# Expert results added straight into the output tensor, and the token stage's loads moved into the program's first part

**Profile.** One profiled execution on the slowest core, in us unless ns is written; L12 is line 12 of the kernel. 1 busy time (PEld: TensorE's weight loads), 2 busy tenths in 40 slices (PEclk: granted clock), 3 DMA queues, 4 the chain that ended last, 5 costly groups with the idle time before them and its releaser, 6 DMA issues. The chain is left out here.

```text
span 1398.6 us, 19465 instructions
## 1 busy us (share of the span) xinstructions
PE 1229.4 (88%) x7230; PEld 859.8 (61%) x7230; DVE 730.1 (52%) x1848; ACT 514.3 (37%) x1135; POOL 263.5 (19%) x256
## 2 busy tenths in 40 slices
PE   5888789999999999999989898975499999999990
PEld 3565455555556564646735454543389999999990
DVE  2776654646565565647424555445245555464620
ACT  1123224343343434343234443521254536354520
POOL 2300010201011111101110022323112223232331
PEclk9889669999999999999989999976699999999995
DMA  3155000003000300000070010101234453435224
GB/s 79 36 135 155 0 1 1 1 1 110 1 1 1 110 1 1 1 1 1 1 293 12 12 46 35 54 35 57 70 96 87 91 113 67 111 70 137 25 26 108
DMA packets 57725, 76.41 MB, mean 55 GB/s; under 512 B 11360, under 2 KB 51552, under 8 KB 57056
## 3 DMA queue, kind: packets, MB, share of 16 engines
q1 hardware_dynamic: 44080, 57.94, 13.9%
q0 software_dynamic: 11904, 15.31, 6.5%
q10 hardware_dynamic: 1648, 1.90, 0.5%
HBM read 49.62 MB, written 28.66 MB: 56 GB/s over the span
## 5 line engine op out<-in xcount | busy, mean ns | idle before, releaser
L1976 POOL DMA_INDIRECT mixed_rows<-shared,token_of x64 | 105.1, 1643 | 290.9 <-DMA mixed_rows<-shared,token_of 195.8
L1100 DVE TENSOR_REDUCE neg_max<-banks 128x8 f32<-128x1024 f32 x64 | 78.3, 1223 | 133.8 <-PE banks L723 129.6
L2016 PE MATMUL banks<-w_proj_hi,gelu_hi 128*120 128x256 f32 x512 | 144.2, 282 | 1.4 <-DVE shared L2070 1.4
L2016 PE MATMUL banks<-w_proj_hi,gelu_lo 128*120 128x256 f32 x512 | 143.2, 280 | 0.0
L2016 PE MATMUL banks<-w_proj_lo,gelu_hi 128*120 128x256 f32 x512 | 142.8, 279 | 0.0
L2051 ACT ACTIVATE hidden<-banks 128x480 f32<-128x480 f32 x128 | 71.6, 559 | 167.0 <-issue 159.1
L2104 DVE TENSOR_TENSOR gelu_lo<-hidden,gelu_hi 128x480 fp32r<-128x480 f32 x128 | 84.3, 659 | 88.3 <-ACT gelu_hi L2053 88.3
L995 ACT ACTIVATE probsT<-banks 128x512 f32<-128x512 f32 x128 | 69.5, 594 | 153.9 <-PE banks L749 153.9
L821 PE MATMUL banks<-h1T,w 128*128 128x512 f32 x224 | 103.9, 606 | 3.9 <-ACT h1T L999 3.4
L832 PE MATMUL banks<-w,ff1T 128*128 128x256 f32 x448 | 106.2, 385 | 0.0
L2001 PE MATMUL banks<-x_expertT_hi,w_fc_hi 128*128 128x480 f32 x256 | 98.5, 385 | 5.4 <-issue 5.4
(11 more groups left out here) (261 smaller groups left out, 2284.5 us busy)
## 6 DMA issues: line engine op xcount, KB each, us to landing
w<-in_L_txt_W SPq DMA_DIRECT2D x8, 1024.0 KB, 8.4
w_raw<-in_L_ffn_c_fc SPq DMA_DIRECT2D x8, 1024.0 KB, 6.7
w_raw<-in_L_ffn_c_proj SPq DMA_DIRECT2D x8, 1024.0 KB, 8.0
dispatched<-zero_rows SPq DMA_DIRECT2D x4, 1950.0 KB, 17.8
shared<-dispatched SPq DMA_DIRECT2D x16, 487.5 KB, 4.7
mixed_rows<-hidden SPq DMA_DIRECT2D x24, 128.0 KB, 1.8
tok_x<-in_x SPq DMA_DIRECT2D x8, 256.0 KB, 3.6
out<-mixed_rows SPq DMA_DIRECT2D x2, 768.0 KB, 8.3
```

Of the source, the lines that this page charges most:

```text
L1100: ch.link(nc.vector.tensor_reduce(out=NM[:], in_=ps[:, BA:BA + 2, :].rearrange("p b (i l) -> p (b i) l", i=4), op=ALU.max, axis=AX.X, nega ...
L1976: pool.indirect_dma_start(out=s["acc"], out_offset=bass.IndirectOffsetOnAxis(ap=TI[:, n % RING, t:t + 1], axis=0), in_=YO[:, n % 2, t, :], ...
L2016: last = nc.tensor.matmul(ps[0:CT, 5 + t % 2, 0:D], GH[x][:, h, m, t * CT:(t + 1) * CT], PJ[e % 2][y][:, m, :], start=((m, x, y) == (0, 0, ...
```

**Timings so far.**

| what | before |
|---|---|
| median of 3 runs (lowest to highest) | 1400.01 us (1396.55 to 1400.26) |
| profiled execution: its own time | 1400.52 us |
| profiled execution: its span in the trace | 1398.6 us |
| TensorE (PE) busy in the span | 1229.4 us (88%) |
| VectorE (DVE) busy | 730.1 us (52%) |
| ScalarE (ACT) busy | 514.3 us (37%) |
| GpSimd (POOL) busy | 263.5 us (19%) |
| PE busy, 0 to 5.3 us and 5.3 to 16.3 us | 0 us and 1.63 us |
| PE busy, 1376 to 1398.6 us | 0 us |

**Reference program.**

```python
h = tok(x, ...)                          # q, k, v; exp(w_bias * mask) mixes rows; out_w; layernorm
h = concatenate([h, txt(x_txt, ...)], axis=1)   # 4 transformer layers on the text rows
h = h + attn(layernorm(h), ...)
h = h + moe(layernorm(h), w_g, c_fc, c_proj)    # the last line is what the end of the kernel computes
# moe: out[token] = sum over its (at most two) experts of weight * (gelu(row @ c_fc[e]) @ c_proj[e])
```

**Patch.** The internal tensor `mixed_rows` is dropped: the output tensor itself is declared with 3072 + 128 rows of 256 and takes its place, as the target of the middle stage's row stores and of the scatter-adds. The four copies at the end and their semaphore go; SyncE still waits for all scatter-adds. The host returns the first 3072 rows. In the first part SyncE now issues the three weight loads, the constants and the first image, ScalarE issues the bias matrix, its mask, the four small biases and the ids, and GpSimd sets the row of ones; their tiles are allocated ahead of the stage for that. Three loads (`tok_outw`, two of `tok_gb`) get a semaphore of their own, `to_load`, which the first output projection and VectorE wait for; the first projection waits for the four small biases alone.

```diff
-        s["acc"] = nc.dram_tensor("mixed_rows", [N + P, D], F32, kind="Internal").ap()
+        s["acc"] = out
 ...
             @blk.sync
             def _(sp):
+                for i, n in enumerate(("L0_tok_Wq_w", "L0_tok_Wk_w", "L0_tok_Wv_w")):
+                    sp.dma_start(ti["wraw"][:, i, :], a[n]).then_inc(tg["tw_load"], 16)
                 sp.dma_start(K[:], a["const"]).then_inc(k_ld, 16)
+                sp.dma_start(ti["X1"][0:F, 0, :], a["x"][0].rearrange("c l h -> c (l h)")).then_inc(tg["x_loaded0"], 16)
                 lift(sp, 0)
             @blk.scalar
             def _(act):
+                act.dma_start(ti["wb"][:], a["L0_tok_w_bias"].rearrange("(c p) s -> p c s", p=P)).then_inc(tg["tm_load"], 16)
+                act.dma_start(ti["msk"][:], a["L0_tok_local_mask"].rearrange("(c p) s -> p c s", p=P)).then_inc(tg["tm_load"], 16)
+                for i, n in enumerate(("L0_tok_Wq_b", "L0_tok_Wk_b", "L0_tok_Wv_b")):
+                    act.dma_start(ti["WT"][F:F + 1, :, i * F:(i + 1) * F], a[n].rearrange("(o h n) -> o h n", o=1, h=1).to_broadcast([1, HT, F])).then_inc(tg["tb_load"], 16)
+                act.dma_start(ti["WT"][F:F + 1, :, 3 * F:], a["L0_tok_out_b"].rearrange("(o h n) -> o h n", o=1, n=F)).then_inc(tg["tb_load"], 16)
                 act.dma_start(s["ids"][0][:], ...)
                 lift(act, 1)
             @blk.gpsimd
             def _(pool):
+                pool.memset(ti["X1"][F:F + 1, :, :], 1.0).then_inc(tg["tw_ready"], 1)
                 lift(pool, 3)
 ...
 # tok_phase, SyncE: the loads above are gone from here
             batch_in(1)
-            sp.dma_start(ow[:], ...).then_inc(g["tb_load"], 16)      # and both of tok_gb
+            sp.dma_start(ow[:], ...).then_inc(g["to_load"], 16)
 # TensorE
             def out_project(t, tt):
+                if (t, tt) == (0, 0):
+                    pe.wait_ge(g["to_load"], START + 16 * 3)
 ...
-            pe.wait_ge(g["tb_load"], START + 16 * 7)
+            pe.wait_ge(g["tb_load"], START + 16 * 4)
 # VectorE, ahead of the loop over images
-            dve.wait_ge(g["tb_load"], START + 16 * 7)
+            dve.wait_ge(g["to_load"], START + 16 * 3)
 # expert_phase, SyncE (and ScalarE likewise)
             for h in range(2):
                 sp.wait_ge(g[f"sw_added{h}"], 16 * E * TH)
-            for i in range(2):
-                sp.dma_start(out[i * (N // 4):(i + 1) * (N // 4), :], s["acc"][i * (N // 4):(i + 1) * (N // 4), :]).then_inc(g["out_stored"], 16)
-            sp.wait_ge(g["out_stored"], START + 16 * 4)
 # kernel
-    out = nc.dram_tensor("out", (B, TPB * P, D), F32, kind="ExternalOutput").ap()
+    out = nc.dram_tensor("out", (N + P, D), F32, kind="ExternalOutput").ap()
-    return r.results[0]["out"]
+    return r.results[0]["out"][:N].reshape(B, TPB * P, D)
```

More of the change, by code:

```diff
@@ L109, in lift @@
                 eng.sem_inc(x, START)
[L110 to L134, removed]
         txt_mem, expert_mem = ExitStack(), ExitStack()
@@ L163, in program @@
                               NMP=shared(txt_mem, "shift_parts", [P, 4, 32], BF16))
+        tok_mem = ExitStack()
+        ti = dict(wraw=shared(tok_mem, "tok_wraw", [F, 3, F], F32), WT=shared(tok_mem, "tok_wt", [F + 1, HT, 4 * F], F32), wb=shared(tok_mem, "tok_wbias", [P, 2, L_TOK], F32),
+                  msk=shared(tok_mem, "tok_mask", [P, 2, L_TOK // 4], I32), X1=shared(tok_mem, "tok_x", [F + 1, 2, L_TOK * HT], F32))
+        s["tok_in"] = ti
+        tg = dict(built)[tok_phase]
+        blk = nc.Block()
@@ new lines, in program, with _ @@
+        with blk:
+            @blk.sync
+            def _(sp):
+                for i, n in enumerate(("L0_tok_Wq_w", "L0_tok_Wk_w", "L0_tok_Wv_w")):
+                    sp.dma_start(ti["wraw"][:, i, :], a[n]).then_inc(tg["tw_load"], 16)
+                sp.dma_start(K[:], a["const"]).then_inc(k_ld, 16)
+                sp.dma_start(ti["X1"][0:F, 0, :], a["x"][0].rearrange("c l h -> c (l h)")).then_inc(tg["x_loaded0"], 16)
+                lift(sp, 0)
+            @blk.scalar
+            def _(act):
+                act.dma_start(ti["wb"][:], a["L0_tok_w_bias"].rearrange("(c p) s -> p c s", p=P)).then_inc(tg["tm_load"], 16)
[3 more added lines that the diff above has]
+                act.dma_start(ti["WT"][F:F + 1, :, 3 * F:], a["L0_tok_out_b"].rearrange("(o h n) -> o h n", o=1, n=F)).then_inc(tg["tb_load"], 16)
+                act.dma_start(s["ids"][0][:], a["x_txt"].rearrange("b n -> n b"), allow_slow_non_contiguous=True).then_inc(dict(built)[txt_phase]["ids_loaded"], 16)
+                lift(act, 1)
+            @blk.vector
+            def _(dve):
+                lift(dve, 2)
+            @blk.gpsimd
+            def _(pool):
+                pool.memset(ti["X1"][F:F + 1, :, :], 1.0).then_inc(tg["tw_ready"], 1)
+                lift(pool, 3)
+            @blk.tensor
+            def _(pe):
+                lift(pe, 4)
@@ L164, in program @@
         for f, made in built:
+            s[f.__name__] = made
+        for f, made in built:
+            if f is txt_phase:
+                tok_mem.close()
             if f is mid_phase:
@@ L230, in tok_phase @@
     if made is None:
-        names = ["tw_load", "tb_load", "tm_load", "tw_mask", "tw_exp", "tw_tr", "tw_ready", "x_loaded0", "x_loaded1", "proj_done", "tokact_done", "ekv_done",
+        names = ["tw_load", "tb_load", "to_load", "tm_load", "tw_mask", "tw_exp", "tw_tr", "tw_ready", "x_loaded0", "x_loaded1", "proj_done", "tokact_done", "ekv_done",
                  "mix_done", "y_done", "yt_tr", "yt_done", "o_done", "tvar_done", "trstd_done", "tok_out",
@@ L236, in tok_phase @@
     nc, a, K, ident, Hs, ps, sb = s["nc"], s["a"], s["K"], s["ident"], s["Hs"], s["ps"], s["sb"]
[L237 to L240, removed]
+    wraw, WT, wb, msk, X1 = (s["tok_in"][x] for x in ("wraw", "WT", "wb", "msk", "X1"))
     ewT = sb("tok_ewT", [P, 2, L_TOK])
@@ L243, in tok_phase @@
     gb = sb("tok_gb", [P, 2, D])
-    X1 = sb("tok_x", [F + 1, 2, L_TOK * HT])
     EK = sb("tok_ek", [P, 2, 2, 2 * D])
@@ L271, in batch_in @@
                 sp.dma_start(X1[0:F, t % 2, :], x[t]).then_inc(g[f"x_loaded{t % 2}"], 16)
[L273 to L278, removed]
             batch_in(1)
-            sp.dma_start(ow[:], a["L0_tok_out_w"].rearrange("(c p) n -> p c n", p=P)).then_inc(g["tb_load"], 16)
-            sp.dma_start(gb[:, 0, :], a["L0_tok_ln_g"].partition_broadcast(P)).then_inc(g["tb_load"], 16)
-            sp.dma_start(gb[:, 1, :], a["L0_tok_ln_b"].partition_broadcast(P)).then_inc(g["tb_load"], 16)
+            sp.dma_start(ow[:], a["L0_tok_out_w"].rearrange("(c p) n -> p c n", p=P)).then_inc(g["to_load"], 16)
+            sp.dma_start(gb[:, 0, :], a["L0_tok_ln_g"].partition_broadcast(P)).then_inc(g["to_load"], 16)
+            sp.dma_start(gb[:, 1, :], a["L0_tok_ln_b"].partition_broadcast(P)).then_inc(g["to_load"], 16)
             for t in range(2, B):
@@ L290, in _ @@
         def _(pool):
-            pool.memset(X1[F:F + 1, :, :], 1.0).then_inc(g["tw_ready"], 1)
             pool.wait_ge(s["consts_loaded"], 16)
@@ L445, in columns_out @@
                 nc.scalar.activation(YT[:, tt, :, :].rearrange("p c n -> p (c n)"), ps[:, 6, 0:D], ACT.Copy).then_inc(g["yt_done"], 1)
-            act.dma_start(wb[:], a["L0_tok_w_bias"].rearrange("(c p) s -> p c s", p=P)).then_inc(g["tm_load"], 16)
-            act.dma_start(msk[:], a["L0_tok_local_mask"].rearrange("(c p) s -> p c s", p=P)).then_inc(g["tm_load"], 16)
             act.wait_ge(g["tw_mask"], START + 1)
@@ L1898, in expert_phase @@
         names = ["ew_loaded0", "ew_loaded1", "xe_loaded0", "xe_loaded1", "xe_tr", "xt_hi", "xt_done", "fc_mm", "w_split0", "w_split1",
-                 "fc_hi", "fc_lo", "pj_hi", "pj_lo", "gelu_done", "g_hi", "g_split", "down_mm", "meta_eq", "meta_done", "ye_done", "sw_added0", "sw_added1", "out_stored"]
+                 "fc_hi", "fc_lo", "pj_hi", "pj_lo", "gelu_done", "g_hi", "g_split", "down_mm", "meta_eq", "meta_done", "ye_done", "sw_added0", "sw_added1"]
         return {n: sem(n) for n in names}
@@ L1959, in _ @@
             weights_raw(E - 1, 1)
-            out = s["out"].rearrange("b t d -> (b t) d")
             for h in range(2):
                 sp.wait_ge(g[f"sw_added{h}"], 16 * E * TH)
-            for i in range(2):
-                sp.dma_start(out[i * (N // 4):(i + 1) * (N // 4), :], s["acc"][i * (N // 4):(i + 1) * (N // 4), :]).then_inc(g["out_stored"], 16)
-            sp.wait_ge(g["out_stored"], START + 16 * 4)
         @blk.gpsimd
@@ L2055, in _ @@
                         weight_hi(n, m // 2)
[L2056 to L2060, removed]
         @blk.vector
```

**Outcome.** Faster: a run takes 1.1% less time than it did.

| | before | after |
|---|---|---|
| median (lowest to highest), 6 runs each | 1401.2 us (1396.55 to 1402.9) | 1385.08 us (1384.1 to 1386.77) |
| ratio, 95% interval | 1 | 0.9891 (0.9874 to 0.9907) |
| profiled execution: span | 1398.6 us | 1384.5 us |
| first projection starts | 16.28 us | 11.47 us |
| last scatter-add issued | 1382.38 us | 1377.79 us |

The kernel is faster by 1.1%. In the two profiled executions 1382.38 - 1377.79 = 4.6 us are gained ahead of the last scatter-add's issue and 16.2 - 6.7 = 9.5 us behind it, together the 14.1 us between the spans. The medians lie 16.1 us apart, because the profiled executions are not the median ones: they took 1400.52 and 1386.27 us.

The account below looks back on a forecast made before the run. The prediction took chains of waits at both ends, with TensorE idle, to set the end time. 1400.0 - 3.8 (start) - 10.7 (end) = 1385.5 us, range 1380.5 to 1391.0 us.

Parts of the forecast that it names:

- At both ends a chain of waits sets the time: Program's start and end: chains of waits set the end time with TensorE idle; 3.8 us and 10.7 us gained there.
- The first part grows by ScalarE's six extra transfers, 3.2 us, from 5.3 to 8.5 us: First part: ScalarE issues six more transfers of about 0.55 us, moving the part's end from 5.3 to 8.5 us.
- Mask to copy, 3.2 us, and 0.7 us for the table load: Before first projection: mask, exponential, transposes, copy take 3.2 us, unhidden table load about 0.7; start near 12.5 us, 3.8 gained.
- The token stage moves up whole: Token stage after the first projection: one dependent chain, so it moves up whole with the start's 3.8 us gain.
- 10.7 us at the end, because a close of 1.7 us behind the last landing stays: Program's end: copies and close take 12.4 us; the estimated 1.7 us close behind the last landing stays, 10.7 us gained.
- The target tensor does not matter: Expert stage: 64 scatter-adds take 396 us, 24.8 us for each four; adding into another target does not change that.

Follow-up runs that it names:

- the output part alone: Kernel before with stores and scatter-adds going into the output tensor and the four copies gone, first part as before: 1389.65 us, ratio 0.9914.
- the loads alone: Changed kernel with mixed_rows and the four copies put back, keeping the token loads in the first part and the split wait: 1397.17 us, ratio 0.9974.

**Why the prediction was right.**

The main cause is the four copies of the expert rows into the output. They held the last 12 us of the program with no compute engine at work, from 1386.2 us, when the last scatter-add had landed, to 1398.2 us, when SyncE saw them landed. With the scatter-adds going into the output tensor itself nothing is left to copy. The smaller cause is the first projection, which starts 4.8 us sooner. With the output part alone the kernel took 1389.65 instead of 1401.08 us (ratio 0.9914, 0.9879 to 0.9948), and with the earlier loads and the shorter wait alone 1397.17 us (0.9974, 0.9961 to 0.9987).

- *At both ends a chain of waits sets the time.* Right: the trace places 4.6 us of the gain ahead of the last scatter-add's issue and 9.5 us behind it, and the busy time of TensorE is the same (1229.4 and 1229.9 us).
- *The first part grows by ScalarE's six extra transfers, 3.2 us, from 5.3 to 8.5 us.* Wrong by 1.0 us. The transfers were sized well enough (ScalarE's drain moved by 3.8 us, from 3.5 to 7.3 us), but they were added to the wrong engine's end. 5.3 us was TensorE's: its 28 semaphore raises ran from 0.8 to 5.0 us. ScalarE was 1.6 us ahead of it, so the part grew by 2.2 us only, to 7.5 us.
- *Mask to copy, 3.2 us, and 0.7 us for the table load.* Right: from 7.59 to 11.37 us it took 3.8 us, and 0.1 us more to the projection. The start's gain was 4.8 us instead of 3.8 us. Taking the late loads out of the first projection's wait gave 2.15 us of it alone (the projection then started at 14.13 us, behind the first image); the earlier issue is needed for the rest.
- *The token stage moves up whole.* In the main: of 4.8 us, 4.6 us were left at the last scatter-add. Single executions do not show this to the tenth. Under the same start 3.7 us were left with the loads alone and 6.5 us with an extra wait of GpSimd at the end; with only the late loads taken out of that wait, 0.9 of 2.15 us. From the first projection to the last scatter-add's issue the six profiled executions took 1364.0 to 1367.4 us; the granted clock, told below, accounts for part of that. That the start's gain reaches the end rests on the ten runs with the loads alone, 0.13 to 0.39% faster.
- *10.7 us at the end, because a close of 1.7 us behind the last landing stays.* Mis-sized. The 1.7 us were reckoned from the median landing of ScalarE's two copies, 10.6 us behind the first one's issue; the copy that counts is the second, issued at 1386.9 us and landed 11.3 us later, at 1398.2 us. So the close behind the copies' landing was 0.4 us. After, it is 2.8 us behind the scatter-add's, since GpSimd's own closing drain, which the copies had hidden until then, now ends last, at 1384.2 us. Removing 12.0 us of copying therefore gave 9.5 us. A term that waits behind a removed one was missing. The copies' row and the landings (min/median/max in us) of the scatter-adds and copies from 1330 us on, before:

```profile
L2060 ACTq DMA_DIRECT2D out<-mixed_rows x2: 604/728/851, 1386.2 to 1386.9; - x2
...
DMA to landing us min/median/max: 3.7/4.0/11.3
```

- *The target tensor does not matter.* Right: a scatter-add still lands 4.0 us after its issue (median, before and after).

The two wrong terms, 1.0 us too little at the start and 1.2 us too much at the end, nearly cancel, and that is luck: the mechanism was right and the range held, but 1385.5 us met 1385.08 us closer than its terms deserved. The sum also set out from 1400.0 us, where more runs put the kernel before at 1401.2 us.

The Trainium skill, DMA: Bandwidth & Descriptors, section "Anatomy of one DMA — SWDGE (gpsimd) path", puts most of the fixed cost of about 2 us of a transfer that GpSimd issues behind its last byte, in the confirmation of the write. The copies, which SyncE and ScalarE issued, show such a delay: by the view of the transfers, their last bytes moved before 1396.0 us, and SyncE's wait passed at 1398.2 us. GpSimd's own last scatter-add after the change does not agree: its bytes moved from 1379.8 to 1381.1 us, to within the view's 0.2 us, and SyncE's wait passed at 1381.7 us, so 2.0 us lay between its issue and the first byte and 0.6 us behind the last one, and the measurement decides.

**What to carry to other kernels.**

A result that is accumulated in an internal tensor and copied out at the end costs the whole copy, landing included, with nothing to hide it; accumulate in the output tensor where its rows can be laid out for it (here with 128 spare rows that the host drops). When a last or first step goes, look up the end of every other engine there, drains and semaphore raises included: the next one behind it sets what is gained (here 9.5 instead of 12.0 us). The same holds for what is added: an engine that has slack in a stretch takes new work for nothing up to that slack (here ScalarE's 1.6 us).

**What the runs showed of the hardware that was not expected.**

- GpSimd's drain at the end of the expert stage took 6.68 to 6.78 us in the five kernels where it starts with the last scatter-add, and ended 2.5 to 2.6 us after that one's landing where this was last (1381.7 to 1384.2 us, 1383.9 to 1386.5 us). With the wait for the landing put ahead it still took 3.0 us. At the end of the first part the same instruction took 41 ns. At the end of the expert stage other engines' drains are long too, though none was last: before the change TensorE's took 2.31 us, VectorE's 0.52 us and ScalarE's 0.40 us, SyncE's 7 ns. The Trainium skill, VectorE: DVE Perf Modes, section "The DRAIN you can't avoid", speaks of drains of about 12 ns from a kernel's preamble and postamble on all five engines. The first part's 7 to 41 ns are near that; the expert stage's are not, SyncE's apart, and the measurement decides.
- TensorE raised 28 semaphores in 4.2 us, 0.15 us each; ScalarE raised 29 in 2.2 us, 0.08 us each. An equal share made TensorE the slowest.
- Executions part by some 2 us where the kernels do the same work. From the first projection to the first residual (VectorE's first sum of an output projection and its input rows) it took 22.7 us before, 23.0 us after, 23.6 us with the loads alone, and 21.2 and 21.1 us with the output part alone and with GpSimd's extra wait. These five had mean granted clocks between 16 and 40 us of 0.91, 0.93, 0.93, 1.00 and 1.00 of full speed (2.4 GHz; the lower level is 1.2 GHz):

```profile
16.00:40.00 24.00, 20.46 (x56) 13.43 (x55) 11.78 (x28) 3.77 (x13) 14.44 (x18) 0.93 0.28 66
```

This row is of the windows view of the kernel after (window, its length, busy time and instructions of PE, PEld, DVE, ACT and POOL, then the granted clock, the share of DMA time and GB/s). TensorE had been idle ahead of the first projection but for seven small transposes.

The clock accounts for a part of this. The four matmuls of the first output projection took 1.9 us in the first three executions, at a granted clock of 0.50, and 1.0 us in the other two, at 1.00; in all five TensorE had waited 2.05 us for VectorE shortly ahead of them. The first eight mixing matmuls took 5.60, 5.96, 6.67, 5.15 and 5.14 us, all at a granted clock of 1.00. The two groups after the change,

```profile
20.14 5.96 PE L329 MATMUL banks<-tok_ek,tok_ewT 128*128 128x512 f32 x8 [1.48 <-DVE tok_ek L510]
...
32.56 1.92 PE L345 MATMUL banks<-tok_outw,tok_yT 128*128 128x256 f32 x4
```

and with GpSimd's extra wait:

```profile
20.14 5.14 PE L329 MATMUL banks<-tok_ek,tok_ewT 128*128 128x512 f32 x8 [1.48 <-DVE tok_ek L510]
...
31.54 1.03 PE L345 MATMUL banks<-tok_outw,tok_yT 128*128 128x256 f32 x4
```

What makes the clock fall, or the mixing matmuls take longer, in one execution and not in another was not tried.
